# Moving two pieces of GpSimd work in a four-layer transformer kernel: a mask table to ScalarE, a bias addition to the end of its block's queue

## What was changed

The bias addition of layer 0 goes to the end of its block's list, and on GpSimd it also waits until VectorE has split the next block's h. The four table operations leave GpSimd for ScalarE, one ahead of each of the activations of up 3 to 6 in the first block of layer 2's MLP; there `Copy` scales the mask, and `Identity` gives ident - ident * mask with the help of a small tensor, no_seq. That tensor takes 32 bytes of each partition, and what is placed behind it (mx, sm, ri, mask_rows, pb, pt, at_hi, at_lo, hid32, hid_hi, hid_lo, the weights) moves up by 32 bytes; h_hi and h_lo stay. A line ahead of at_hi sets its address to 32 modulo 64.

```diff
     if layer == 0:
         return [nxt("stats"), prev("divide"), own("q", 0), own("q", 1), own("k", 0), nxt("norm"), own("k", 1), prev("probs_t"),
-                own("bias"), nxt("turn"), prev("pv"), prev("back"), nxt("split"), own("scores"), own("v", 0), own("v", 1),
-                own("exp"), own("share")]
+                nxt("turn"), prev("pv"), prev("back"), nxt("split"), own("scores"), own("v", 0), own("v", 1),
+                own("exp"), own("share"), own("bias")]
...
+        no_seq = place("no_seq", [P, 2], F32)
...
+        at[0] += 32 - at[0] % 64
         at_hi = place("at_hi", [P, 2, BLK], F32R)
...
+            def mask_table(n):
+
+                g = n % 2
+                if n < 2:
+                    nc.scalar.activation(mask_qs[:, :, g, :], mask_rows[:, :, :], ACT.Copy, scale=MASKED).then_inc(mask_made, 1)
+                else:
+                    nc.scalar.activation(mask_ks[:, :, g, :], mask_rows[:, :, :], ACT.Identity, bias=no_seq[:, g:g + 1],
+                                         scale=col("ident", g)).then_inc(mask_made, 1)
...
+                if PHASES[ph] == ("mlp", 2) and s == "up" and 3 <= k < 7 and is_first(b):
+                    if k == 3:
+                        act.wait_ge(mask_loaded, 16)
+                        act.wait_ge(mask_made, 1)
+                        act.wait_ge(sem["x_done"], n_at("x_done", ph, 0, 1))
+                    mask_table(k - 3)
...
+            nc.vector.tensor_scalar(no_seq[:, :], col("ident", 0, 2), -1.0, None, ALU.mult).then_inc(mask_made, 1)
...
-            def prepare_mask():
-
-                pool.wait_ge(mask_loaded, 16)
-                for g in range(2):
-                    nc.gpsimd.tensor_scalar(mask_qs[:, :, g, :], mask_rows[:, :, :], -MASKED, None, ALU.mult).then_inc(prepared, 1)
-                    nc.gpsimd.tensor_scalar(mask_ks[:, :, g, :], mask_rows[:, :, :], 0.0, col("ident", g), ALU.is_equal, ALU.mult).then_inc(prepared, 1)
...
             def mask_of_block(ph, c, b):
 
+                if c == 0 and is_first(b):
+                    pool.wait_ge(mask_made, 5)
...
                     pool.wait_ge(sem["normed"], n_at("normed", ph, b, 1))
+                    if not isinstance(b, int) or b < blocks - 1:
+                        pool.wait_ge(sem["h"], n_at("h", ph, b + 1, 2))
                     xs = xres[:, bass.ds(b * TILES, TILES), :]
```

More of the change, by code:

```diff
@@ L213, in build @@
         t1_ready = ctx.enter_context(nc.semaphore("t1_ready"))
+        mask_made = ctx.enter_context(nc.semaphore("mask_made"))
         mask_cleared = ctx.enter_context(nc.semaphore("mask_cleared"))
@@ L1266, in prepare_attention @@
                     pool.wait_ge(prepared, prepares[0])
-            def prepare_mask():
-                pool.wait_ge(mask_loaded, 16)
-                for g in range(2):
-                    nc.gpsimd.tensor_scalar(mask_qs[:, :, g, :], mask_rows[:, :, :], -MASKED, None, ALU.mult).then_inc(prepared, 1)
-                    nc.gpsimd.tensor_scalar(mask_ks[:, :, g, :], mask_rows[:, :, :], 0.0, col("ident", g), ALU.is_equal, ALU.mult).then_inc(prepared, 1)
-                prepares[0] += 4
-                pool.wait_ge(prepared, prepares[0])
             def mask_of_block(ph, c, b):
+                if c == 0 and is_first(b):
+                    pool.wait_ge(mask_made, 5)
                 pool.wait_ge(sem["s_full1"], n_at("s_full1", ph, b, -2 if c == 0 else 0))
@@ L1325, in stage_of @@
                             prepare_attention()
-                        if PHASES[ph + 1:ph + 2] == [("attn", 3)]:
-                            prepare_mask()
                     split_next(ph, b)
```

## The computation

```python
# layer 0, single head
h = film(rmsnorm(x, norm1_w), cond, film1_w, film1_b)
Q, K, V = h @ q_w + q_b, h @ k_w + k_b, h @ v_w + v_b
attn = softmax(einsum('bnd,bmd->bnm', Q, K) * D ** (-0.5))
x = x + (einsum('bnm,bmd->bnd', attn, V) @ proj_w + proj_b)
# layer 2, its MLP
x = x + g_mlp * (gelu(modulate(layernorm(x), sh_mlp, sc_mlp) @ W1 + b1, approximate=False) @ W2 + b2)
# layer 3, its attention: 16 heads, keys and queries past a sequence's length are masked
mask = padding_mask[:, None, :] & padding_mask[:, :, None]
attn = softmax(where(mask, einsum('bhnd,bhmd->bhnm', q, k) * scale, -1e9))
```

## Baseline

| what | value |
|---|---|
| time, median of 3 (lowest to highest) | 2184.35 us (2183.79 to 2184.51) |
| the profiled execution's own time | 2190.35 us |
| its span | 2188.6 us |
| mean granted TensorE clock | 0.987 |
| PE busy | 2071.5 us (95%) |
| DVE busy | 1338.6 us (61%) |
| ACT (ScalarE) busy | 981.0 us (45%) |
| POOL busy | 429.3 us (20%) |
| chain that ended last: PE, DVE, issue, POOL, ACT | 79%, 9%, 7%, 2%, 2% |

### One profiled run, no edit

How to read it: one execution, slowest core, us unless ns; L and a number is a source line. 1 busy time by engine, 2 the same in 40 slices (tenths; PEclk the granted TensorE clock), 3 DMA queues, 4 the chain that set the end, 5 groups by cost and what they waited for, 6 DMA issues and landing times.

```text
span 2188.6 us, 44429 instructions
## 1 busy us (share of the span) xinstructions
PE 2071.5 (95%) x15652; PEld 1680.1 (77%) x15652; DVE 1338.6 (61%) x2536; ACT 981.0 (45%) x1577; POOL 429.3 (20%) x385
## 2 busy tenths in 40 slices
PE   6998999999999999999999999997999999998998
PEld 5786887777777788877777777775788777787887
DVE  5865655776766656654544555456666677775664
ACT  2434554444444333334444444443444555454443
POOL 3532001322221111101111121123300322210000
PEclk9999999999999999999999999999999999999999
DMA  6000000000000000000000000000000000000000
GB/s 216 20 15 8 8 7 11 16 8 14 7 7 11 20 10 19 12 13 7 7 6 5 5 0 5 5 1 13 8 5 5 16 6 10 5 5 1 29 19 29
DMA packets 18405, 33.38 MB, mean 15 GB/s; under 512 B 1298, under 2 KB 12050, under 8 KB 17810
## 3 DMA queue, kind: packets, MB, share of 16 engines
q1 hardware_dynamic: 18322, 32.25, 4.5%
HBM read 28.06 MB, written 4.19 MB: 15 GB/s over the span
## 4 chain that ended last, share of the span: by engine, by line
PE 79%; DVE 9%; issue 7%; POOL 2%; ACT 2%; DMA 0%; DVEq 0%; SPq 0%; ACTq 0%; POOLq 0%
PE psum L588 21%; PE psum L589 20%; PE psum L590 20%; PE psum L685 4%; PE psum L698 3%; PE psum L630 2%; PE psum L717 2%; DVE xn L1074 2%; PE psum L783 2%; PE psum L731 2%; PE psum L674 1%; PE psum L523 1%; DVE h_lo L1095 1%; PE psum L705 1%; DVE pb L1150 1%
## 5 line engine op out<-in xcount | busy, mean ns | idle before, releaser
L588 PE MATMUL psum<-h_hi,w_lo 128*128 128x512 f32 x1120 | 465.2, 415 | 10.7 <-DVE h_lo L1095 6.3
L590 PE MATMUL psum<-h_hi,w_hi 128*128 128x512 f32 x1120 | 446.3, 398 | 0.0
L589 PE MATMUL psum<-h_lo,w_hi 128*128 128x512 f32 x1120 | 445.5, 398 | 0.0
L1202 DVE TENSOR_TENSOR hid_lo<-hid,hid_hi 128x512 fp32r<-128x512 f32 x256 | 200.9, 786 | 268.8 <-ACT hid_hi L949 268.5
L949 ACT ACTIVATE hid_hi<-hid 128x512 fp32r<-128x512 f32 x256 | 161.8, 632 | 224.5 <-PE psum L590 135.1
L588 PEld LDWEIGHTS psum<-h_hi,w_lo 128*128 128x128 f32 x1120 | 212.9, 190 | 64.4 <-issue 11.3
L590 PEld LDWEIGHTS psum<-h_hi,w_hi 128*128 128x128 f32 x1120 | 212.4, 190 | 51.3
L1291 POOL TENSOR_TENSOR rstd<-ms,half_t 128x4 f32<-128x4 f32 x64 | 66.3, 1036 | 920.8 <-DVE ms L1069 475.1
L589 PEld LDWEIGHTS psum<-h_lo,w_hi 128*128 128x128 f32 x1120 | 213.0, 190 | 42.5
L1147 DVE TENSOR_REDUCE mx<-psum 128x8 f32<-128x512 f32 x192 | 132.4, 690 | 163.1 <-PE psum L674 108.9
L944 ACT ACTIVATE hid<-psum,vec 128x512 f32<-128x512 f32 x192 | 132.0, 687 | 203.4 <-PE psum L590 201.6
(11 more groups left out here) (139 smaller groups left out, 3646.2 us busy)
## 6 DMA issues: line engine op xcount, KB each, us to landing
stage<-in_w_dram SPq DMA_DIRECT2D x24, 256.0 KB, 2.7
stage<-in_w_dram SPq DMA_DIRECT2D x8, 512.0 KB, 3.6
out_dram<-xres SPq DMA_DIRECT2D x8, 512.0 KB, 2.9
xres<-in_x_dram SPq DMA_DIRECT2D x1, 3584.0 KB, 18.5
modw_mod<-in_modw_dram SPq DMA_DIRECT2D x2, 1536.0 KB, 13.6
stage<-in_w_dram SPq DMA_DIRECT2D x8, 384.0 KB, 3.3
stage<-in_w_dram SPq DMA_DIRECT2D x8, 192.0 KB, 2.3
modw_film<-in_modw_dram SPq DMA_DIRECT2D x1, 1024.0 KB, 7.4
```

The source lines that it names most:

```text
L588: nc.tensor.matmul(dst, s_lo, m_hi, start=start and j == 0, stop=False)
L589: nc.tensor.matmul(dst, s_hi, m_lo, start=False, stop=False)
L590: ins = nc.tensor.matmul(dst, s_hi, m_hi, start=False, stop=stop and j == len(pairs) - 1)
L1202: nc.vector.tensor_tensor(hid_lo[:, slot, :], hid32[:, slot, :], hid_hi[:, slot, :].bitcast(F32), ALU.subtract).then_inc(sem["hid"], 1)
```

## On the chip

The kernel now needs 1.7% less time.

| what | before | after |
|---|---|---|
| median of 4 runs (lowest to highest) | 2184.43 us (2183.79 to 2187.27) | 2148.9 us (2146.82 to 2150.09) |
| span of the profiled execution | 2188.6 us | 2148.3 us |
| mean granted TensorE clock | 0.987 | 0.993 |
| POOL busy | 429.3 us | 405.0 us |
| ACT busy | 981.0 us | 987.4 us |

The ratio is 0.9834, 95% interval 0.9817 to 0.9851: 35.5 us less by the medians. The forecast was 2158 us, 26 us less, with 2148 to 2170 as its range.

What follows compares the result with a forecast made beforehand. TensorE, 95% busy, was taken to bound the kernel, so only its few waits could be won. Sum: 2184.35 - 14 (layer 0) - 14 (mask tables) + 1.5 (ScalarE) = 2158 us, range 2148 to 2170.

Steps and rivals of the forecast that it cites:

- The two named mechanisms: Layer 0's bias addition off VectorE's normalizing, 14 us less; layer 2's mask tables off GpSimd, 14 us less, 1.5 added for ScalarE.
- VectorE is held while GpSimd works on SBUF.: Layer 0: GpSimd's bias addition holds VectorE's normalizing (4.01 us); once moved, it should end near 77.75, some 2.35 us earlier.
- Layer 0 would gain 14 us, 2.0 in each of seven blocks.: Layer 0: the loop from rstd to the next stats has little slack, so seven blocks shorten by 2.0 us each.
- The mask tables would give 14 us, less 1.5 for ScalarE.: Layer 2's MLP: shorter waits and fewer slow matmuls give 12 to 18 us, say 14; four ScalarE operations add 0 to 3.
- The moved bias would meet nothing that matters.: Layer 0, behind the split: the bias meets VectorE work mostly reading PSUM; the slower case had rstd delayed 2.4 us per block.
- Matmuls from at_hi start closer together than those from h_hi, so the moved operands lose up to 7 us, if the address is the reason.: Matmuls reading at_hi start 0.229 us apart, those reading h_hi, 32 bytes off a multiple of 64, 0.2335; loss up to 7 us.

## Looking back

### Why the prediction was right, and where its sum was short

The main cause of the measured outcome is shown: GpSimd's bias additions and mask tables no longer run beside VectorE's normalizing operations (xn), for which TensorE then waited. The bias addition moved alone brought 16.0 us (2185.9 to 2169.9), the bias left in its place in the queue but started only behind the normalizing 14.5 (2186.56 to 2172.04), and the mask tables 11.8 more (2169.9 to 2158.12). The second cause is where the buffers lie: 32 unused bytes ahead of them, and nothing else, brought 10.0 us (2185.9 to 2175.89).

The forecast was 2158 us with a range from 2148, and 2148.9 was measured. The two named mechanisms were forecast at 26.5 us together and measured at 27.8 (an estimated 3 of them the addresses', since in that kernel all had moved by 64 bytes); the 9 to 10 us of the addresses weren't in the sum. That the time still lies in the range, by 0.9 us, is luck.

- **VectorE is held while GpSimd works on SBUF.** Right. The four xn operations of a block in layer 0 fell from 4.01 to 1.92 us (1.66 were foreseen), TensorE's wait from 2.37 to 0.28. With only the start of the bias put off, xn also took 1.92 us: the overlap is the cause, not the place in the queue. The Trainium skill, SBUF — State Buffer, section Who interferes with whom, says that VectorE in a two-port mode and GpSimd exclude each other for a whole instruction. The trace agrees: in layer 2's MLP the xn operations still take 6.51 us beside memsets of 3.52 and 1.92 us, and one of the four takes 5.44 us of that, about as long as both memsets.
- **Layer 0 would gain 14 us, 2.0 in each of seven blocks.** Nearly right in sum, with one part left out: 15.1 us in the trace, 16.0 with the bias moved alone. The first block gave only 0.9 us, and three gave 2.1. The other three gave 2.6 to 2.7, since before the change the granted clock fell to about 0.6 over the 4 us behind their wait; in one of them it was 0.57 from 80 to 84 us before the change and 1.00 in the same stretch afterwards, and TensorE's eight transposes fell from 1.97 to 1.09 us. The forecast counted no clock there; in the trace it is worth some 1.8 us (three blocks, 0.6 us each).
- **The mask tables would give 14 us, less 1.5 for ScalarE.** About right: 12.5 forecast, 11.8 measured. Some of the 11.8 may be the addresses', as everything had also moved by 64 bytes; the one block with the tables shortened by 11.1 us in the traces. The expected end of xn with the clearing of two buffers left 2.9 us of the 8.30 us wait; 2.81 were left. The 3.38 us wait went. The stretch at half clock behind it was 5.7 us long, so it cost some 2.8 us; in the kernel with the bias moved alone it was some 3.4 us long and cost 1.6, less than the 2.4 to 5.5 that had been allowed for. ScalarE's four operations took 1.89 to 2.08 us each and caused no wait, where 1.5 us had been added.
- **The moved bias would meet nothing that matters.** Right for the bias: at its new place VectorE takes the statistics of the next block beside it, not only operations that read PSUM, but these took 1.41 us as always, and rstd (the power -0.5, which GpSimd does next) wasn't delayed. Not foreseen was that h_lo (VectorE's split of the next block) now meets GpSimd's weight split, 2.40 us in place of 1.42. The same section of the Trainium skill names this case too, a VectorE instruction with two SBUF inputs against a GpSimd instruction that reads SBUF; the trace agrees with these two durations.
- **Matmuls from at_hi start closer together than those from h_hi, so the moved operands lose up to 7 us, if the address is the reason.** Wrong, and this is the step that made the sum short. The address is a reason, but in the other direction: 32 unused bytes ahead of these buffers brought 10.0 us. The step judged by the address of the activations alone and left out that of the weights. With the weights alone moved 5.0 us came (2185.9 to 2180.89), with the operands at (the attention's output) and hid (the MLP's hidden block) moved by 32 bytes and the weights by 64 it was 1.7 (2186.56 to 2184.89), an interval that reaches no change. In the sum the term stood as 0.

From before down to the change the medians step by 16.0 (bias), 11.8 (mask tables, with a move by 64 bytes) and 9.2 us (the 32 bytes), together 37.0. In the session in which the change was timed it measured 35.5, as the two medians of before differ by 1.5. Runs of one kernel spread over 3 to 9 us, so this difference says nothing. The profiled executions differ by 40.3 us. Part of that is chance: the inner blocks of layer 1's attention are 38.8 us long, or 40.5 with a stretch at half clock, and such stretches come and go from kernel to kernel, in four of six in the trace of before, three in that of after, none with the weights moved alone.

Open is which pair of addresses sets the pace of a matmul. The rule that h and its weights, or hid and its weights, should stand alike modulo 64 explains that h's means fell with the whole change. It doesn't explain those with the weights alone moved (395 ns in place of 392), nor that h_hi,w_hi fell from 398 to 395 when all moved by 64 bytes and nothing changed modulo 64.

### What to carry to other kernels

Work given to a little-used GpSimd isn't free: look what VectorE does in the same microseconds, and whether TensorE waits for it. Put such work beside VectorE operations that the trace shows unchanged by it (here the statistics, 1.41 us, and the addition that reads PSUM, 1.29 us with and without the bias beside it), or give it to ScalarE where its steps have idle time. That an operation reads only one SBUF tensor isn't enough: the normalizing reads one (xres, with rstd as a scalar) and was held. A change that places a new tensor moves all that stands behind it; time an unused tensor of the same size alone before the gain is put down to the rest.

### What the runs showed of the hardware that was not expected

- The address of SBUF operands changes the pace of back-to-back matmuls: h_hi,w_hi 398 ns on average before, 392 with 32 bytes ahead of the weights and other operands, at a granted clock of 1.00, h_hi itself not moved; hid_hi,w_hi 392 and 394. Five blocks without a wait took 119.58 us in place of 120.44, 0.7% less, and the kernel 10 us of 2186. With a shift of 64 bytes they took 120.17 us.
- After a wait of TensorE of 2.37 us (it was busy for 1.78 us of the 4.00 from 76 to 80 us) the granted clock was 0.57 over the next four microseconds. After another wait of 2.37 us, two blocks later, it stayed at 1.00 (110.5 to 114.5 us); what tells the two apart is open.
- Clearing a buffer on GpSimd, which only writes, holds VectorE's normalizing as well: 6.51 us where the operations take 1.9 us with only a division beside them.
